# Expert slots in blocks of 128: fifteen tiles of two blocks and nine of one instead of twenty-three of two

### Which function is being tuned?

```python
logits = einsum('bsej,bsj->bse', softmax(q[..., :, None] * k[..., None, :]), v)   # 2048 tokens, E = 8
top_logits, idx = top_k(logits, 2)
scores = softmax(top_logits)
for e in range(8):                      # w1[e]: 1408 x 256, w2[e]: 256 x 704
    a, g = split(x_rep @ w1[e].T, 2)
    he = (silu(a) * g) @ w2[e].T
    out = out + where(expert_ids == e, he, 0)
out = (out * scores).reshape(N, 2, 256).sum(1)
x = x + out
```

### What does the change do?

Slots come in blocks of 128. An expert with n choices gets ceil(n / 128) blocks, as pairs and at most one lone block. The program has 24 tiles in a fixed order, 15 of two blocks and 9 of one (tiles 0, 3, 6, 9, 12, 14, 17, 20 and 23), 39 blocks in place of 46. A lone tile does every step on 128 slots instead of 256 and loads the same weights as a pair. `place` works out pairs and lone blocks apart, the list of experts is made after the inversion (`tile_experts`), and the first tile's weights wait for that list too. The inversion stays in one piece, and there are still two weight buffers (`WB`).

```diff
-NT = (TOP * TOK + E * (ST - 1)) // ST
-NH = NT * ST // P
+NH = (TOP * TOK + E * (P - 1)) // P
+LONE = E + 1
+PAIRED = (NH - LONE) // 2
+NT = PAIRED + LONE
+LONE_AT = [round(n * (NT - 1) / (LONE - 1)) for n in range(LONE)]
+COUNT = [1 if i in LONE_AT else 2 for i in range(NT)]
+UPTO = [sum(COUNT[:i]) for i in range(NT + 1)]
...
+WB = 2
...
                     def load(i, e):
-                        j = i % 2
-                        after(sp, ag_done, UN * (i - 1))
+                        j = i % WB
+                        after(sp, ag_done, UN * (i - WB + 1))
                         sp.dma_start(w1p[:, j].rearrange("p c z f -> p c (z f)"),
                                      wsp[e, 0:DC].rearrange("o c p z f -> p (o c) (z f)")).then_inc(w1_in[j], 16)
-                        after(sp, y_done, i - 1)
+                        after(sp, y_done, i - WB + 1)
...
-                    load(0, slice(0, 1))
                     sp.wait_ge(te_ready, 1)
-                    for i in range(1, NT):
-                        e = sp.value_load(tei[0:1, i:i + 1], min_val=0, max_val=E - 1)
+                    for i in range(NT):
+                        h = UPTO[i]
+                        e = sp.value_load(tei[0:1, h:h + 1], min_val=0, max_val=E - 1)
                         load(i, bass.ds(e, 1))
-                    sp.wait_ge(sc_done, 32 * NT)
+                    sp.wait_ge(sc_done, 16 * NH)
...
                     def gather(i):
                         after(pool, xt_done, i - 2)
-                        for half in range(2):
-                            h = 2 * i + half
+                        for half in range(COUNT[i]):
+                            h = UPTO[i] + half
...
                         hot = pick[:].rearrange("p k t e -> p (k t) e")
-                        step(dve.tensor_tensor(rank[:], proj[:, 0:NR].rearrange("p (n e) -> p n e", e=E),
-                                               tcount[:, 2].unsqueeze(1).to_broadcast([P, TOP * TILES, E]), ALU.add))
-                        step(dve.tensor_tensor(rank[:], rank[:], hot, ALU.mult))
-                        step(dve.tensor_reduce(slot[:, 0], rank[:], AX.X, ALU.add))
+                        step(dve.tensor_tensor(rank[:, 0], proj[:, 0:NR].rearrange("p (n e) -> p n e", e=E), each(below), ALU.add))
+                        dve.scalar_tensor_tensor(rank[:, 1], rank[:, 0], 0.0, each(gap), ALU.is_ge, ALU.mult)
+                        step(dve.tensor_tensor(rank[:, 0], rank[:, 0], each(shift), ALU.add))
+                        step(dve.tensor_tensor(rank[:, 0], rank[:, 0], rank[:, 1], ALU.add))
+                        step(dve.tensor_tensor(rank[:, 0], rank[:, 0], hot, ALU.mult))
+                        step(dve.tensor_reduce(slot[:, 0], rank[:, 0], AX.X, ALU.add))
...
+                    def tile_experts():
+                        pair_at, lone_at, upto = tcount[0:1, 2], tcount[0:1, 3], tcount[0:1, 5]
+                        step(dve.tensor_tensor(te8[:], iota_t[:].unsqueeze(3).to_broadcast([1, 2, NH, E]),
+                                               tcount[0:1, 2:4].unsqueeze(2).to_broadcast([1, 2, NH, E]), ALU.is_ge))
+                        step(dve.tensor_reduce(tef[:, 0:2], te8[:], AX.X, ALU.add))
+                        dve.tensor_scalar(tef[:, 2], iota_t[:, 0], upto[:, E - 1:E], None, ALU.is_lt)
+                        step(dve.tensor_tensor(tef[:, 3], tef[:, 0], tef[:, 1], ALU.subtract))
+                        step(dve.tensor_tensor(tef[:, 3], tef[:, 3], tef[:, 2], ALU.mult))
+                        dve.scalar_tensor_tensor(tei[:], tef[:, 3], -1.0, tef[:, 1], ALU.add, ALU.add).then_inc(te_ready, 1)
...
                     place()
+                    invert(0, NH, 0)
+                    keep_rows(0, NH, 0)
+                    tile_experts()
                     low_rows(0)
...
                     def up(i, u):
+                        w = P * COUNT[i]
                         blocks = [(0, 0, 4 * u), (1, 0, 4 * u + 1), (0, 1, 4 * u + 2), (1, 1, 4 * u + 3)]
                         for bank, part, block in blocks if u < UN - 1 else blocks[0:3]:
-                            at = slice(ST * part, ST * part + ST)
+                            at = slice(w * part, w * part + w)
                             for c in range(DC):
                                 for z, y in PARTS:
-                                    mm = pe.matmul(score[:, 2 * (g % 2) + bank, at], w1p[:, i % 2, c, z, P * block:P * block + P], xp[:, i % 2, y, c, :],
+                                    mm = pe.matmul(score[:, 2 * (g % 2) + bank, at], w1p[:, i % WB, c, z, P * block:P * block + P], xp[:, i % 2, y, c, 0:w],
...
                     def down(i):
                         pe.wait_ge(hel_ready, UN * i + UN)
-                        pe.wait_ge(w2_in[i % 2], 48 * (i // 2) + 48)
-                        after(pe, y_kept, 2 * (i - 1))
-                        for half in range(2):
+                        pe.wait_ge(w2_in[i % WB], 48 * (i // WB) + 48)
+                        after(pe, y_kept, UPTO[max(i - 1, 0)])
+                        for half in range(COUNT[i]):
```

More of the change, by code:

```diff
@@ L55 @@
 ST = 256
-NT = (TOP * TOK + E * (ST - 1)) // ST
-NH = NT * ST // P
+NH = (TOP * TOK + E * (P - 1)) // P
[5 more added lines that the diff above has]
+UPTO = [sum(COUNT[:i]) for i in range(NT + 1)]
+SUBS = []
+for tile_count, whole_before, lone_before in zip(COUNT, [sum(c == 2 for c in COUNT[:i]) for i in range(NT)],
+                                                 [sum(c == 1 for c in COUNT[:i]) for i in range(NT)]):
+    SUBS += [2 * whole_before, 2 * whole_before + 1] if tile_count == 2 else [2 * PAIRED + lone_before]
 NR = TOP * TILES * E
@@ L1247, in program @@
             iota_hi = c2.enter_context(nc.sbuf_tensor("iota_hi", [P, NH], F32))
-            iota_t = c2.enter_context(nc.sbuf_tensor("iota_t", [1, NT], F32))
+            iota_t = c2.enter_context(nc.sbuf_tensor("iota_t", [1, 2, NH], F32))
             upper = c2.enter_context(nc.sbuf_tensor("upper", [P, P], BF16))
@@ L1263, in program @@
             totb = c2.enter_context(nc.sbuf_tensor("totb", [P, TOP, P], BF16))
[L1264 to L1267, removed]
+            cnt = c2.enter_context(nc.sbuf_tensor("cnt", [P, 3, E], I32))
+            tcount = c2.enter_context(nc.sbuf_tensor("tcount", [P, 9, E], F32))
+            t88 = c2.enter_context(nc.sbuf_tensor("t88", [P, 2, E, E], F32))
+            rank = c2.enter_context(nc.sbuf_tensor("rank", [P, 2, TOP * TILES, E], F32))
             slot = c2.enter_context(nc.sbuf_tensor("slot", [P, 3, TOP * TILES], F32))
             sloti = c2.enter_context(nc.sbuf_tensor("sloti", [P, 3, TOP * TILES], I32))
-            te8 = c2.enter_context(nc.sbuf_tensor("te8", [1, NT, E], F32))
-            tef = c2.enter_context(nc.sbuf_tensor("tef", [1, NT], F32))
-            tei = c2.enter_context(nc.sbuf_tensor("tei", [1, NT], I32))
+            te8 = c2.enter_context(nc.sbuf_tensor("te8", [1, 2, NH, E], F32))
+            tef = c2.enter_context(nc.sbuf_tensor("tef", [1, 4, NH], F32))
+            tei = c2.enter_context(nc.sbuf_tensor("tei", [1, NH], I32))
             sval = c2.enter_context(nc.sbuf_tensor("sval", [P, TOP, TILES], F32))
@@ L1276, in program @@
             hot_lo = c2.enter_context(nc.sbuf_tensor("hot_lo", [P, TOP * TILES, P], F16))
-            hot_v = c2.enter_context(nc.sbuf_tensor("hot_v", [P, TOP * TILES, 3, NH], F16))
+            hot_v = c2.enter_context(nc.sbuf_tensor("hot_v", [P, TOP * TILES, 3 * NH], F16))
             away = c2.enter_context(nc.sbuf_tensor("away", [P, NH], F32))
@@ L1281, in program @@
             wslot = c2.enter_context(nc.sbuf_tensor("wslot", [P, NH], F32))
-            w1p = c2.enter_context(nc.sbuf_tensor("w1p", [P, 2, DC, 2, WP], F16))
-            w2p = c2.enter_context(nc.sbuf_tensor("w2p", [P, 2, 2, FT, D], F16))
+            w1p = c2.enter_context(nc.sbuf_tensor("w1p", [P, WB, DC, 2, WP], F16))
+            w2p = c2.enter_context(nc.sbuf_tensor("w2p", [P, WB, 2, FT, D], F16))
             xs = c2.enter_context(nc.sbuf_tensor("xs", [P, 3, 2, D], F32))
@@ L1291, in program @@
             iota_in = sem("iota_in")
-            w1_in, w2_in = ([sem(f"{n}{j}") for j in range(2)] for n in ("w1_in", "w2_in"))
+            w1_in, w2_in = ([sem(f"{n}{j}") for j in range(WB)] for n in ("w1_in", "w2_in"))
             he_clear = sem("he_clear")
@@ L1350, in scatter @@
                     def scatter(i):
-                        pool.wait_ge(y_kept, 2 * i + 2)
-                        after(pool, sc_done, 32 * i)
-                        for half in range(2):
-                            h = 2 * i + half
+                        pool.wait_ge(y_kept, UPTO[i + 1])
+                        after(pool, sc_done, 16 * UPTO[i])
+                        for half in range(COUNT[i]):
+                            h = UPTO[i] + half
                             pool.indirect_dma_start(acc_d, bass.IndirectOffsetOnAxis(ap=to_row[:, h:h + 1], axis=0),
@@ L1423, in place @@
```

(107 more changed lines are left out.)

### What did one profiled run look like?

One profiled execution on the slowest core, in us unless ns is written; L12 is line 12 of the kernel. 1 busy time (PEld: TensorE's weight loads), 2 busy tenths in 40 slices (PEclk: granted clock), 3 DMA queues, 4 the chain that ended last, 5 costly groups with the idle time before them and its releaser, 6 DMA issues. The chain is left out here.

```text
span 1982.0 us, 59111 instructions
## 1 busy us (share of the span) xinstructions
PE 1791.1 (90%) x24694; PEld 1186.4 (60%) x24715; DVE 1397.1 (70%) x3567; ACT 1307.9 (66%) x1587; POOL 1310.5 (66%) x683
## 2 busy tenths in 40 slices
PE   3799999999999999999999999999578881999996
PEld 1346666666666666566666666665345671888884
DVE  5468888888888888788888888887376566444442
ACT  2258788878888788888888788887555450333331
POOL 1248988888888888888888988887442001344442
PEclk9789999999999999999999999999688875999998
DMA  4444455444544455344544455442266773587774
GB/s 154 158 105 126 115 154 130 112 124 139 135 121 123 113 155 134 105 130 120 150 126 118 118 148 136 111 127 58 78 223 205 240 252 129 164 235 227 223 220 122
DMA packets 170379, 290.51 MB, mean 147 GB/s; under 512 B 56354, under 2 KB 137506, under 8 KB 169954
## 3 DMA queue, kind: packets, MB, share of 16 engines
q1 hardware_dynamic: 161282, 274.67, 47.3%
q0 software_dynamic: 8832, 12.06, 3.1%
HBM read 168.56 MB, written 34.08 MB: 102 GB/s over the span
## 5 line engine op out<-in xcount | busy, mean ns | idle before, releaser
L394 POOL TENSOR_TENSOR pl<-pT,ph 128x1024 f16<-128x1024 f32 x416 | 881.5, 2131 | 181.4 <-ACT ph L630 181.0
L524 DVE CUSTOM_DVE_ANT_0 junk<-ring,mbias 128x804 bf16<-128x804 f32 x512 | 507.2, 991 | 170.4 <-issue 159.8
L628 ACT ACTIVATE pT<-score,lift 128x1024 f32<-128x1024 f32 (+1 forms) x416 | 464.5, 1117 | 73.8 <-PE o_acc L758 38.0
L630 ACT ACTIVATE ph<-score,lift 128x1024 f16<-128x1024 f32 (+1 forms) x416 | 464.3, 1116 | 0.0
L697 PE MATMUL ring<-wvp,cp 128*128 128x256 f16 (+1 forms) x2496 | 311.2, 276 | 4.4 <-DVE kl L487 0.5
L685 PE MATMUL ring<-cp,wkp 128*128 128x402 f16 x1536 | 307.6, 337 | 5.1 <-DVE kst L453 1.8
L697 PEld LDWEIGHTS ring<-wvp,cp 128*128 128x128 f16 (+1 forms) x2496 | 236.3, 100 | 82.4 <-issue 50.0
L388 POOL TENSOR_TENSOR cp<-cx,cp 128x804 f16<-128x804 f32 x128 | 251.4, 1984 | 48.8 <-ACT cp L588 48.8
L712 PE MATMUL ring<-kh,qm 32*128 32x402 f16 x1024 | 265.2, 338 | 19.5 <-DVE mx L524 10.2
L617 ACT ACTIVATE kh<-ring,bks 128x402 f16<-128x402 f32 x256 | 155.2, 606 | 174.7 <-PE ring L685 174.7
L758 PE MATMUL o_acc<-v,pl 128*128 128x33 f16 (+1 forms) x3328 | 242.2, 179 | 0.0
(11 more groups left out here) (219 smaller groups left out, 2132.3 us busy)
## 6 DMA issues: line engine op xcount, KB each, us to landing
cx<-in_ctxT SPq DMA_DIRECT2D x32, 1601.0 KB
w1p<-wsp SPq DMA_DIRECT2D x23, 1408.0 KB, 8.3
kst<-kh SPq DMA_DIRECT2D x256, 100.5 KB
msk<-in_mask SPq DMA_DIRECT2D x64, 400.2 KB, 5.4
kst<-kh SPq DMA_DIRECT2D x256, 99.6 KB, 2.5
wsp<-w_parts SPq DMA_DIRECT2D x24, 704.0 KB, 4.6
w2p<-wsp SPq DMA_DIRECT2D x23, 640.0 KB
kst<-kl SPq DMA_DIRECT2D x128, 100.5 KB
```

Of the source, the lines that this page charges most:

```text
L394: pool.tensor_tensor(pl[:, u].rearrange("p h q -> p (h q)"), pT[:, u], ph[:, u].rearrange("p h q -> p (h q)"), ALU.subtract).then_inc(pl_r ...
L524: dve.tensor_tensor_reduce(junk[:, n % 2], ring[:, 0:2, 0:KW], mbias[:, j, 2 * KW * half:2 * KW * half + 2 * KW].rearrange("p (c k) -> p c ...
L628: act.activation(pT[0:n, u].rearrange("k (h a q) -> k a h q", a=2, q=S), scored, ACT.Exp, bias=lift[0:n, 0:1], scale=SSCALE)
L630: act.activation(ph[0:n, u].rearrange("k h (a q) -> k a h q", a=2), scored, ACT.Exp, bias=lift[0:n, 0:1], scale=SSCALE).then_inc(exp_done, 1)
```

### How fast was the old version?

| | |
|---|---|
| median of 3 runs | 1987.52 us (1982.24 to 1989.49) |
| profiled execution | 1983.85 us, span 1982.0 us |
| PE busy | 1791.1 us (90%) |
| DVE busy | 1397.1 us (70%) |
| ACT busy | 1307.9 us (66%) |
| POOL busy | 1310.5 us (66%) |
| expert stage, from 1638 us to the end | 344 us |

### What was expected?

The prediction took TensorE, busy for all 60 us shown, to bound the expert stage. It summed 36 + 1.6 - 9 - 4 to about 24 us saved, forecasting 1963 us, range 1950 to 1977 us.

### Did it help?

Change in run time: -1.6%.

The changed kernel takes 1954.41 us (1950.09 to 1956.76, 4 runs) beside 1987.43 us for the kernel before: ratio 0.9835, 95% interval 0.9808 to 0.9863, 33.0 us saved. The profiled execution took 1956.76 us, span 1955.0 us.

A forecast was written before the change was run, and what follows sets the result against it.

The forecast's parts named there:

- The main cause: Expert stage: TensorE sets the pace; 23 tiles at 11.99 us become 15 plus nine lone ones, 276 to 240 us, 36 us saved.
- The price of a 128-column product: Up products of a lone tile: about 0.066 us each instead of 0.111 us, 4.4 us for 66.
- The milder rival: Lone tiles' up products held by weight loads at 98 ns each: 8.8 us a tile, about 1973 us; no separate chance.
- The waits for weights: Lone tiles in the expert stage: 1 us of waiting for w1p charged to each of nine, 9 us lost.
- the strong rival: Expert stage: weight stream sets pace, about 11.5 us per tile; stage stays 276 us, about 1991 us; no separate chance.
- The start: Start of the expert stage: first weights come after the expert list, second set queues behind them; 4 us lost.
- The end: End of the kernel: one scatter fewer gives back 1.6 us.
- 36 + 1.6 - 9 - 4: Whole kernel: tile time saved, plus scatter at the end, less weight waits, less the start; about 24 us saved.

### Why was the prediction right, and which of its terms were off?

The time, 1954.4 us, lay inside the range (1950 to 1977 us) and faster was right; 33 us were saved where 24 us were forecast.

- **The main cause was named: TensorE does less.** A pair of blocks takes 11.99 us on it. A lone tile takes 66 x 0.0575 + 2.07 + 0.22 = 6.1 us, so 15 pairs and nine lone tiles against 23 pairs make 8 x 11.99 - 9 x 6.1 = 41 us less. Shown by putting work back on TensorE alone: with the lone tiles' up products widened to 256 columns the kernel took 1975.2 us, and with their down products doubled as well 1989.2 us, against 1984.2 us for the kernel before in the same runs, although it still gathered, gated and scattered seven blocks fewer. Beside TensorE's time those blocks are worth about 3 us there, all at the end, where the last tile is a lone one: the last wait is 2.1 us instead of 3.0 us, and from the start of the last down product to the end of the span it is 13.6 us instead of 15.8 us.
- **The price of a 128-column product was too high.** The prediction took 0.066 us, set between half of 0.111 us and the 0.073 to 0.076 us of narrower products in the attention. The chain shows 1.38 us for 24, 0.0575 us each, so nine lone tiles cost 9 x 66 x 0.0085 = 5 us less than forecast. What failed is the reading of the narrow products. 0.073 and 0.076 us are the busy time of a group of instructions over its count; the two groups run in turn and each product is drawn 0.18 to 0.19 us long, so that both groups count the same time. In the trace of the kernel before, at the full granted clock, these products start about 27 ns apart, as the lines below show: narrower products are quicker, and half of 0.111 us was the nearest estimate. The Trainium skill, TensorE: Matmul & The Clock Gate, Back-to-back issue gap, has two prices for 128 columns: its formula for a product by itself at the full clock, N / 2.4 + 2.5 ns, makes 55.8 ns, and its figure for a stream of load and product pairs is about 81 ns. This trace, which is such a stream, agrees with the first within 2 ns and differs from the second; the measurement decides.

Of the kernel before, products of 66 and 33 columns one by one (start us, length us):

```profile
302.13 0.18 PE L758 MATMUL o_acc<-v,pl 128*128 128x33 f16 x1
302.16 0.19 PE L753 MATMUL o_acc<-v,ph 128*128 128x66 f16 x1
302.19 0.18 PE L758 MATMUL o_acc<-v,pl 128*128 128x33 f16 x1
302.21 0.19 PE L753 MATMUL o_acc<-v,ph 128*128 128x66 f16 x1
302.24 0.18 PE L758 MATMUL o_acc<-v,pl 128*128 128x33 f16 x1
```

- **The milder rival, 98 ns for each product by its weight load, did not come.** The loads still last 98 ns each, and products follow at 57.5 ns. The duration of one load is not the spacing of loads: the 24 loads of one up unit of a lone tile lie within 1.34 us, so that they overlap one another. The kernel before could have told it, as its narrow products, about 27 ns apart, have loads of 96 to 97 ns each.
- **The waits for weights were right in kind and too many.** The prediction charged 1 us to each of nine lone tiles, though its own figures, 9.5 us needed in a period of 9 us, make half a us, and no row gave the 9.5 us. Measured were 4.8 us in five waits in the running stage, 4.2 us of it at tiles of two blocks one or two behind a lone tile and 0.6 us at a lone one. The chain shows them: the end of a tile's down products lets three `w2p` issues go, about 2 us, and only behind them goes the next `w1p`, which takes 8 to 10 us to land; from that end to the landing it was 11.2 to 13.1 us. With the next `w1p` issued ahead of `w2p` the kernel took 1948.5 us, and with a third pair of buffers 1947.3 us (the intervals of both overlap that of the change); from the first up product to the last down product it was 246.0 and 246.5 us instead of 252.2 us, and in neither did a tile after the first wait for `w1p`. So the strong rival, a weight stream that sets the pace at 11.5 us a tile, did not come: 24 tiles in 252.2 us are 10.5 us each, DMA was 0.84 busy over 60 us with two buffers and with three, and only the start of each transfer was late.
- **A wait that was left out.** After a lone tile's two short up units, 1.38 us each, the down products of the pair before it wait for VectorE's `hep`, 0.6 us as a rule (the profile puts five such waits down to issue; the one at 1720.84 us ends at 1721.45 us, as the subtraction that writes `hep` has run from 1720.71 to 1721.39 us). With the 2.1 us ahead of the last down products these waits came to 6.4 us, against 3.0 us in the kernel before. With those for `w1p` and 1.2 us of small ones TensorE was idle 12.4 us after its first up product, against 3.7 us before the change: that is 8.7 us more, most of the 41 - 31 = 10 us that did not arrive. It comes near the 9 us that the prediction charged for waits, which is luck: only 4.8 us of it are the waits that were meant.
- **The start cost nothing, where 4 us were charged.** The first up product comes 44.7 us into the stage instead of 44.6 us. Before, the gathered rows came last; now the first weights do, asked for only after the expert list and landing 6.76 us after issue, and the two fall at the same time. The second tile's weights held nobody up either: the next wait on the chain is VectorE's split of its rows.
- **The end gave back 1.0 us, not 1.6 us.** One scatter fewer stands behind the last tile, but the one that is left waits until the scatter before it has landed: its rows are ready at 1940.94 us, that landing comes at 1941.79 us, and it starts at 1942.53 us.

Term by term the sum was 36 + 1.6 - 9 - 4 = 24.6 us; measured were 31.1 us in the tiles (36 - 9 = 27 forecast), 0 at the start and 1.0 at the end, 32 us in the stage.

### What carries over to other kernels?

Where TensorE is full and the padding of run-time groups is work on it, a finer block is worth its products, even though each part-filled tile loads its weights whole; price a product from the starts of its neighbours in the trace and not from the busy time of a group: here products of 256 columns followed at 0.111 us, of 128 at 0.0575 us, and of 66 and 33 in turn at about 0.027 us. A shorter tile shortens every period that hid a transfer: look which issue queue stands ahead of the next weights, since reordering the issues removed the same waits here as a third buffer. To find out what a saving consists of, put the work back on one engine alone and leave the rest as it is.

### What did the runs show of the hardware that was not expected?

- 128-column products with a new 128 x 128 weight load each ran at 57.5 ns at the full granted clock, although each load lasts 98 ns; products of 66 and 33 columns in the attention, with loads of 96 to 97 ns, started about 27 ns apart.
- With DMA 0.84 busy over 60 us, a 1,408 KB transfer issued behind `w2p` took 8 to 10 us to land. DMA throughput was not what the tiles waited for: with a third buffer DMA was 0.84 busy over the same 60 us, and no tile after the first waited for `w1p`.
- In the kernel before, the last 36 down products took 5.99 us after a 3.03 us wait, while the granted clock of the 2 us from 1962 us was 0.50, the lower of its two levels (1.2 GHz); the 36 of the tile before took 4.41 us by the same measure. With the lone tiles' up products widened and their down products doubled, the last 36 took 5.99 us as well, after 2.07 us of waiting. In the kernel after, the last 18 took 2.24 us after 2.08 us of waiting, at the full granted clock and no longer than 18 elsewhere (2.23 us). So a last wait can cost clock as well as time, here 1.6 us, and its length alone does not tell whether it will.
